# Local attention scores from fp32 tiles of 32 rows, the heads set apart among zeros, in place of 48 rows of bf16 parts

**Profiler page.** How to read it: one execution, slowest core, us unless ns; L and a number is a source line. 1 busy time by engine, 2 the same in 40 slices (tenths; PEclk the granted TensorE clock), 3 DMA queues, 4 the chain that set the end, 5 groups by cost and what they waited for, 6 DMA issues and landing times.

```text
span 489.1 us, 14112 instructions
## 1 busy us (share of the span) xinstructions
PE 404.5 (83%) x5356; PEld 295.6 (60%) x5356; DVE 335.6 (69%) x1122; ACT 175.2 (36%) x378; POOL 115.7 (24%) x182
## 2 busy tenths in 40 slices
PE   3277978996999699969998799959995999875567
PEld 2245724774787368736875487727873677564446
DVE  4844366777787678775887578757876686677454
ACT  1211430542454235432545146414542353333023
POOL 4600030131413231231215041504131310130104
PEclk9999997899999889997999799969998899989579
DMA  4640075015001500070005200340015000000000
GB/s 136 181 137 3 3 97 157 6 26 76 1 14 24 77 2 12 7 83 7 12 0 68 28 8 5 44 52 0 12 22 53 0 13 3 2 1 12 0 1 13
DMA packets 25251, 17.09 MB, mean 35 GB/s; under 512 B 2945, under 2 KB 23937, under 8 KB 25217
## 3 DMA queue, kind: packets, MB, share of 16 engines
q1 hardware_dynamic: 22176, 12.96, 15.6%
q10 hardware_dynamic: 3040, 3.67, 3.6%
HBM read 9.02 MB, written 1.05 MB: 21 GB/s over the span
## 4 chain that ended last, share of the span: by engine, by line
PE 50%; issue 14%; DMA 11%; DVE 10%; SPq 9%; ACT 2%; POOL 2%; DVEq 0%; POOLq 0%; ACTq 0%
DMA K<-parts_s 10%; PE F L891 6%; PE A L714 4%; PE M L859 4%; PE A L691 4%; PE A L711 3%; SPq L266 3%; SPq L271 3%; PE M L818 3%; PE O L733 3%; PE F L859 3%; PE A L686 3%; PE M L860 3%; PE F L860 2%; SPq L295 2%
## 5 line engine op out<-in xcount | busy, mean ns | idle before, releaser
L416 POOL TENSOR_TENSOR inter<-inter,cbs 128x256 f32<-128x256 f32 x64 | 44.8, 726 | 132.9 <-ACT cbs L560 119.2
L384 POOL TENSOR_TENSOR l_ve_s<-l_mv_s,eps 128x2 f32<-128x2 f32 x32 | 8.3, 259 | 209.5 <-DVE l_mv_s L1091 209.5
L686 PE MATMUL A<-mask_s,identb 128*128 128x384 bf16 x64 | 25.9, 404 | 32.2 <-DMA K<-parts_s 29.1
L486 ACT ACTIVATE PT<-A 128x512 f32<-128x512 f32 x64 | 37.3, 594 | 35.4 <-PE A L714 34.7
L1121 DVE TENSOR_REDUCE mx<-A 128x4 f32<-128x384 f32 x64 | 35.5, 555 | 19.6 <-PE A L691 19.2
L891 PE MATMUL F<-md_s,inter 128*128 128x128 f32 x288 | 42.9, 283 | 1.1 <-POOL inter L416 1.0
L891 PEld LDWEIGHTS F<-md_s,inter 128*128 128x128 f32 x288 | 37.5, 191 | 5.8 <-POOL inter L416 3.7
L818 PE MATMUL M<-PG,AT 128*128 128x128 f32 x256 | 37.0, 292 | 0.0
L859 PE MATMUL M<-x4T,mg_s 128*128 128x256 f32 x96 | 36.0, 461 | 0.4 <-DVE inter L1342 0.4
L1096 DVE TENSOR_SCALAR l_xn_s<-x_s,l_mv_s,l_rs_s 128x128 f32<-128x128 f32 x64 | 25.1, 432 | 16.1 <-POOL l_rs_s L387 16.0
L818 PEld LDWEIGHTS M<-PG,AT 128*128 128x128 f32 x256 | 33.6, 205 | 0.5
(11 more groups left out here) (230 smaller groups left out, 890.2 us busy)
## 6 DMA issues: line engine op xcount, KB each, us to landing
Q<-parts_s SPq DMA_DIRECT2D x40, 64.0 KB
K<-parts_s SPq DMA_DIRECT2D x40, 64.0 KB
x_s<-in_x SPq DMA_DIRECT2D x8, 128.0 KB, 6.1
ctxT_s<-in_ctxT SPq DMA_DIRECT2D x8, 128.0 KB, 5.8
ctx_all<-in_ctxT SPq DMA_DIRECT2D x1, 1024.0 KB, 8.0
ctxn<-in_ctx SPq DMA_DIRECT2D x8, 128.0 KB, 5.7
out<-y SPq DMA_DIRECT2D x8, 128.0 KB, 1.9
mg_s<-in_mg SPq DMA_DIRECT2D x1, 576.0 KB, 7.2
```

The costliest lines, as they stand in the source:

```text
L416: pool.tensor_tensor(inter[:, c, :], inter[:, c, :], cbs[:, c % 4, :], ALU.mult)\
L486: nc.scalar.activation(PT[:, n % 2, 8 * (k % 2):8 * (k % 2) + 8, :].rearrange("p h q -> p (h q)"), A[k % 2][:, :], ACT.Exp).then_inc(sem[" ...
L686: pe.matmul(bank[:, 0:HG * KT], identb[:, :], mask_s[:, t:t + 1, :].broadcast_to([P, HG, KT]), start=True, stop=False, skip_group_check=True)
```

**Old kernel.**

| what | value |
|---|---|
| time, median of 3 runs | 491.95 us (490.1 to 498.76) |
| span of the profiled execution | 489.1 us |
| own time of the profiled execution | not given apart from the three runs |
| TensorE busy | 404.5 us, 83% |
| weight loads busy | 295.6 us, 60% |
| VectorE busy | 335.6 us, 69% |
| ScalarE busy | 175.2 us, 36% |
| GpSimd busy | 115.7 us, 24% |
| chain that ended last | PE 50%, issue 14%, DMA 11% (K<-parts_s 10%), DVE 10%, SPq 9% |
| exponential of a bank, 128x512 (L486) | 594 ns each, 64 times |
| maximum of a bank, 128x384 (L1121) | 555 ns each, 64 times |
| GpSimd product 128x256 fp32 (L416) | 726 ns each, 64 times |

**Computes.**

```python
q = split(query @ wq.T + bq) * SCALE        # 16 heads x 8, SCALE = 8 ** -0.5
k = split(key @ wk.T + bk)
# blocks of 64 queries against 128 keys (the block before and their own)
scores = jnp.einsum('bhnrd,bhncd->bhnrc', qb, kc)
band = (c >= r) & (c <= r + 64)
valid = band[None] & ((b_idx > 0) | (c[None] >= 64))
attn = softmax(where(valid, scores, finfo.min), axis=-1)
out = einsum('bhnrc,bhncd->bhnrd', attn, vc)
```

**Change tried.** Fp32 scores on 32-row groups.

Heads are laid out so that 32 partitions hold four heads of width 8 (head-major, no longer width-major). `hm` is a 128x4 matrix of ones and zeros; keys and queries are multiplied by it into four copies (`Kbd`, `Qbd`), each of which keeps one head of every group of four and holds zeros for the others. One fp32 matmul with 32 rows then gives four heads. The splitting, the twelve transfers and the buffers Q, K, qk, rem and parts are gone. Masks and row maxima of the key scores come in through one bf16 matmul of 66 rows (`shift`: a one-hot of the query and two rows of maxima). A unit of work is two groups of four heads and fills both banks; before, a unit filled one. The probabilities have a buffer for every pair of blocks in place of one for every block.

```diff
-COMBOS = [(0, 0), (0, 1), (1, 0), (0, 2), (2, 0), (1, 1)]
-ROWS = len(COMBOS) * D0
+ROWS = WIN + 2
...
-            def split_rem(b):
-
-                have(pool, "qk_sb", b)
-                pool.tensor_tensor(rem[:, :, :], qk[:, :, :], parts[:, 0, :, :], ALU.subtract).then_inc(sem["split_r"], 1)
...
+            def keys_apart(b):
+
+                have(pool, "k_sb", b)
+                have(pool, "s_ps", b - 1)
+                pool.tensor_tensor(Kbd[:, :, WIN:], Kd[:, None, WIN:].broadcast_to([P, HG, S]),
+                                   hm[:, :, None].broadcast_to([P, HG, S]), ALU.mult).then_inc(sem["kbd"], 1)
+
+            def queries_apart(b):
+                have(pool, "q_sb", b)
+                have(pool, "st_ps", b - 1)
+                pool.tensor_tensor(Qbd[:, :, :], Qd[:, None, :].broadcast_to([P, HG, S]),
+                                   hm[:, :, None].broadcast_to([P, HG, S]), ALU.mult).then_inc(sem["qbd"], 1)
```

Row scores on TensorE:

```diff
-                for k in range(first, last):
-                    t, hg = k // 4, k % 4
-                    bank = A[(k + 1) % 2]
...
+                for u in range(first, last):
+                    t, pair = u // 2, u % 2
+                    if u == 0:
+                        have(pe, "kbd", b)
+                        have(pe, "q_sb", b)
                         have(pe, "v_sb", b)
                     else:
-                        have(pe, "rowmax", b, k - 2)
...
+                        have(pe, "rowmax", b, 2 * u - 1)
+                    for i in range(2):
+                        pe.matmul(A[i][:, 0:HG * KT], identb[:, :], mask_s[:, t:t + 1, :].broadcast_to([P, HG, KT]),
+                                  start=True, stop=False, skip_group_check=True)
+                    for j in range(P // QT):
+                        for i in range(2):
+                            rows = slice(32 * (2 * pair + i), 32 * (2 * pair + i) + 32)
                             q0 = P * t + QT * j
...
+                            tile = pe.matmul(A[i][QT * j:QT * j + QT, 0:HG * KT], Qd[rows, q0:q0 + QT],
+                                             Kbd[rows, :, q0:q0 + KT], start=False, stop=True,
+                                             skip_group_check=True)
```

Key scores on TensorE:

```diff
-                if k >= 2:
-                    have(pe, "probs", b, k - 2)
...
+                else:
+                    have(pe, "probs", b, 2 * u - 1)
+                for i in range(2):
+                    g = 2 * (u % 2) + i
...
+                        pe.matmul(A[i][:, cols], mask_t[:, min(n, 1), :], q_, start=(n % 2 == 0), stop=False,
+                                  skip_group_check=True)
+                for n in (2 * pair, 2 * pair + 1):
+                    for i in range(2):
+                        g = 2 * (u % 2) + i
+                        rows = slice(32 * g, 32 * g + 32)
+                        last = pe.matmul(A[i][:, HG * WIN * (n % 2):HG * WIN * (n % 2 + 1)],
+                                         Kd[rows, WIN * n:WIN * n + KEYS], Qbd[rows, :, WIN * n:WIN * n + WIN],
+                                         start=False, stop=True, skip_group_check=True)
```

The order on TensorE, in an iteration and in the experts:

```diff
-                    mix(t - 1, 2, 8)
-                if stage1:
-                    for k in range(2):
-                        key_scores(t, k)
-                if stage2:
-                    mix(t - 1, 8, 12)
...
+                    mix(t - 1, 2, 6)
+                if stage1:
+                    key_scores(t, 0)
+                if stage2:
+                    mix(t - 1, 6, 10)
+                if stage1:
+                    key_scores(t, 1)
+                if stage2:
+                    mix(t - 1, 10, 12)
+                if stage1:
+                    key_scores(t, 2)
                     values(t, 0)
...
                 scores(0)
                 gate_up(b, 2)
+                gate_up(b, 3)
                 scores(1)
-                gate_up(b, 3)
-                scores(2)
                 gate_up(b, 4)
-                scores(3)
                 turn_weights(b)
```

More of the change, by code:

```diff
@@ L92, in layers_kernel @@
         s_rows = ctx.enter_context(nc.semaphore("s_rows"))
+        s_hm = ctx.enter_context(nc.semaphore("s_hm"))
+        s_wqk = ctx.enter_context(nc.semaphore("s_wqk"))
+        s_bqk = ctx.enter_context(nc.semaphore("s_bqk"))
+        s_onehot = ctx.enter_context(nc.semaphore("s_onehot"))
         def have(eng, name, b, k=None):
@@ L104, in layers_kernel @@
         w0 = sb("w0_s", [P, 4, P])
-        wq, wk, wv, wo = (w0[:, i, :] for i in range(4))
+        wv, wo = (w0[:, i, :] for i in (2, 3))
         columns = sb("columns_s", [P, 3 + 4 * HC + 3 * C1])
-        bq, bk, bv = (columns[:, i:i + 1] for i in range(3))
+        bv = columns[:, 2:3]
         cw = columns[:, 3:3 + 3 * HC].rearrange("p (c k) -> p c k", k=3)
@@ L127, in layers_kernel @@
         mask_s = sb("mask_s", [P, T, KT], BF16)
-        mask_t = sb("mask_t", [P, 2, WIN], BF16)
+        mask_t = sb("mask_t", [ROWS, 2, KEYS], BF16)
+        hm = sb("hm", [P, HG])
         denom = sb("denom", [P, HG, HG * D0])
@@ L144, in layers_kernel @@
         xnT = sb("xnT", [P, S])
[L145 to L149, removed]
+        Qd = sb("Qd", [P, S])
+        Kd = sb("Kd", [P, WIN + S])
+        Qbd = sb("Qbd", [P, HG, S])
+        Kbd = sb("Kbd", [P, HG, WIN + S])
+        shift = sb("shift", [ROWS, H0, S], BF16)
         V = sb("V", [P, NB, H0 // HG, HG, HG * D0])
@@ L256, in load_ctx @@
                 sp.dma_start(ctxn[:, :, :], a["ctx"][b].rearrange("(t p) d -> p t d", p=P)).then_inc(sem["ctx_in"], 16)
[L258 to L272, removed]
             def spread_max(b):
                 have(sp, "max_lo", b)
+                have(sp, "st_ps", b - 1)
                 for part in range(2):
-                    sp.dma_start(Q[ROWS + part:ROWS + part + 1, :, :], nhl[:, part, :]).then_inc(sem["max_rows"], 16)
+                    sp.dma_start(shift[WIN + part:WIN + part + 1, :, :], nhl[:, part, :]).then_inc(sem["max_rows"], 16)
             def store(b):
@@ L364, in make_masks @@
                 wait_made(pool, s_fill, FILLS, "mask_t")
[L365 to L370, removed]
+                m_ = mask_t[0:WIN, :, :]
+                step(pool.affine_select(out=m_, in_=m_, compare_op=ALU.is_ge, fill=MASKED, base=0,
+                                        pattern=[[0, 2], [1, KEYS]], channel_multiplier=-1))
+                step(pool.affine_select(out=m_, in_=m_, compare_op=ALU.is_ge, fill=MASKED, base=WIN,
+                                        pattern=[[0, 2], [-1, KEYS]], channel_multiplier=1))
+                m_ = mask_t[0:WIN, 0, :]
+                step(pool.affine_select(out=m_, in_=m_, compare_op=ALU.is_ge, fill=MASKED, base=-WIN,
+                                        pattern=[[1, KEYS]], channel_multiplier=0))
             def make_pick():
@@ L439, in _ @@
             make_masks()
-            split_rem(0)
-            split_low(0)
+            pool.wait_ge(s_hm, 1)
+            keys_apart(0)
+            queries_apart(0)
             make_pick()
@@ L460, in front @@
                 have(act, "qk_ps", b)
[L461 to L474, removed]
-                have(act, "st_ps", b - 1)
-                c = len(COMBOS) - 1
-                dst = Q[D0 * c:D0 * c + D0, :, :] if i == 0 else K[D0 * c:D0 * c + D0, :, WIN:]
-                act.dma_start(dst, parts[:, 1, i, :]).then_inc(sem["qk_rows"], 16)
+                have(act, "st_ps", b - 1)
+                nc.scalar.activation(Kd[:, WIN:], A[1][:, S:2 * S], ACT.Identity, bias=bks[:, :], scale=1.0)\
+                    .then_inc(sem["k_sb"], 1)
+                have(act, "s_ps", b - 1)
+                have(act, "qbd", b - 1)
+                nc.scalar.activation(Qd[:, :], A[1][:, 0:S], ACT.Identity, bias=bqs[:, :], scale=SCALE0)\
+                    .then_inc(sem["q_sb"], 1)
             def exps(b, first, last):
                 for k in range(first, last):
-                    n = k // 2
+                    pair, g = k // 4, k % 4
                     have(act, "st_ps", b, k)
-                    have(act, "pv_ps", b, n - 2) if n >= 2 else have(act, "pv_ps", b - 1, n + 2)
-                    nc.scalar.activation(PT[:, n % 2, 8 * (k % 2):8 * (k % 2) + 8, :].rearrange("p h q -> p (h q)"),
-                                         A[k % 2][:, :], ACT.Exp).then_inc(sem["probs"], 1)
+                    have(act, "pv_ps", b - 1, 2 * pair + 1)
+                    nc.scalar.activation(PT[:, pair, :, HG * g:HG * g + HG, :].rearrange("p n h q -> p n (h q)"),
+                                         A[k % 2][:, :].rearrange("p (n c) -> p n c", n=2), ACT.Exp)\
+                        .then_inc(sem["probs"], 1)
             def ffn_in(b):
@@ L636, in _ @@
             load(act, "l1", L1_LOADS)
[L637 to L640, removed]
+            wait_made(act, s_const, CONSTS, "identb")
+            nc.scalar.activation(shift[0:WIN, :, :].rearrange("r h (n q) -> r (h n) q", q=WIN),
```

(83 more changed lines are left out.)

71 lines of the change are left out of this document (33 added, 38 removed).

**Outcome.** Slower: a run takes 10.8% more time than it did.

| | before | after |
|---|---|---|
| time, median | 493.24 us (4 runs, 490.1 to 498.76) | 552.61 us (4 runs, 543.5 to 557.97) |
| ratio | | 1.108, 95% interval 1.093 to 1.123 |
| profiled execution, time / span | - / 489.1 us | 557.97 / 556.3 us |
| mean granted clock of TensorE | 0.923 | 0.877 |
| the seven steady iterations: length, busy time of TensorE, clock | 359.00 us, 320.02 us, 0.93 | 408.10 us, 356.56 us, 0.89 |

The kernel got 11% slower by the ratio.

What follows compares the result with a forecast made beforehand. TensorE bounds the kernel except where it waits for the twelve spreading transfers before each block's first row scores. 492 - 46 (transfer waits, slow clock) + 9 (fp32 work) + 14 (bank waits) = 469 us, range 452 to 488.

Steps and rivals of the forecast that it cites:

- The product ends well before TensorE arrives.: In place of the transfers: one GpSimd product of 128x1024, some four times 726 ns, done well before TensorE arrives.
- 29 us of idle and 17 us of clock come back.: Before each block's first row scores: 29.1 us of transfer waits, and 17 us of slow TensorE clock behind them, go.
- 1.7 us more of waiting an iteration, 14 us.: In the scores, a unit fills both banks and waits for both reads of the unit before: 14 us more.
- Row groups overlap: 9 us.: In the fp32 score tiles on TensorE, row groups likely overlap, so the added work costs 9 us over eight blocks.
- The slower case: Score tiles on TensorE: row groups don't overlap, fp32 tiles cost 60 us, about 519 us; chance of slower 0.12.

**Why the prediction was wrong.**

The prediction took a gain of 46 us from the removed transfers, charged 9 us for fp32 work and 14 us for waits, and came to 469 us. Measured were 552.61 us. Two steps failed: it let the whole wait for the transfers and the slow clock behind it come back, and it put GpSimd's new products at nothing.

**Main cause.** TensorE now waits for VectorE, on a chain that GpSimd's new products make later, and its clock falls behind these waits and in the key scores. With the products cut to a few columns and the first two row maxima moved ahead in VectorE's routing chain, the changed kernel took 502.18 us, and its ratio to the kernel before fell from 1.108 to 1.016: 45 of the 53 us are there. The first edit alone gave 29 us, the second alone 13. The fp32 work is not the main cause: in that kernel, with all its fp32 tiles, seven iterations took 355.7 us against 359.0 before (and 342.9 before with the transfers cut, so some 13 us are left for the fp32 work and the waits together).

**"The product ends well before TensorE arrives."** That step failed most. The product did end in time, and sooner than counted (1.90 us, not four times 726 ns), though there are two an iteration, one for keys and one for queries, where one was counted. TensorE has no wait for a product in the seven iterations. But the product was set against TensorE's arrival alone, and not against the engine beside it. A normalizing multiply of 128x128 fp32 on VectorE, 0.35 us by itself, lasted 1.93 us when a product ran, twice an iteration; the busy time of all these multiplies rose from 25.1 to 45.8 us and fell back to 25.0 with the products cut. Before the change GpSimd had split the operands with two passes of 1.16 us each, and the multiply averaged the same 432 ns as it does without the products: in the iteration looked at, these passes began at 258.43 and 260.33 us, and the multiplies ran at 257.57 to 258.56 and from 262.94 on. So where a pass falls counts, and not its length alone. The Trainium skill, in "SBUF — State Buffer" (Who interferes with whom), says that the two engines share a port pair, that instructions of VectorE in its two-port modes need it and that whichever engine issues second then blocks for the other's whole instruction; the trace agrees, 1.93 us beside a product of 1.90. (That this multiply runs in such a mode is not shown.)

**"29 us of idle and 17 us of clock come back."** The wait was counted as if nothing else stood behind it. TensorE, 5 us earlier, met the routing chain, in which the maxima that its second unit needs stand at links 16 and 19. Idle before the row scores was 31.1 us after the change, 32.2 before. With the transfers cut in the kernel before, and nothing else, it took 471.0 us: they were worth 25 us by the medians and 29 by the ratio, against the 46 of the sum. The seven iterations' idle time fell by 15.0 us there, not by 29, and their clock rose only from 0.93 to 0.94.

**"1.7 us more of waiting an iteration, 14 us."** The right kind of wait in the wrong place and size. It was counted from the lengths of a reader's two instructions (555 or 594 ns). Key scores waited 7.0 us in all for exponentials; but row scores waited up to 3.49 us a time for maxima, which is the place of an instruction in VectorE's queue, not its length. In the setup, where nothing is interleaved, the lock step can be read from the chain of waits of the changed kernel:

```profile
23.05 0.76 PE A L665 x2
23.81 1.57 PE A L671 x16
25.37 1.01 DVE mx L1119 x2
26.43 0.82 PE A L665 x2
```

Writer and reader take turns, 3.45 us a unit, with tiles as slow as at the lower clock (2.5 us a unit where they ran at the upper one, in the run with both edits), four units for each of the first two batch elements, all on the path that ends last. The setup as a whole lost 17.5 us, of which 13 remained in the run without products and with early maxima.

**"Row groups overlap: 9 us."** The mechanism is right, the size somewhat low. Eight fp32 tiles of 384 columns took 0.88 us, and with the tiles of one bank in a row instead of in turns the kernel took 639.72 us (608.0 at the least). The key scores' overlap was less than full: 1.11 us for the four tiles of a unit, where 3.5 us for four units had been counted, 0.87 each. From start to start at the upper clock a unit of row scores takes 1.22 us with its masks (315.59 to 316.81) and one of key scores 1.60 (287.79 to 289.39), so four of each make 11.3 us against 9.6 before: 14 us over eight elements, not 9.

**The clock, which the prediction counted as a gain only.** Over the seven iterations it fell from 0.93 to 0.89, about 20 of their 49.1 us by the estimate given with the profile (408.1 x 0.11 - 359.0 x 0.07). In an iteration of the changed kernel it fell in the third unit of key scores, which starts at 349.00 us after a gap of 0.53 us, and stayed down with TensorE busy throughout (length, then busy us of PE, PEld, DVE, ACT and POOL, then granted clock, DMA share and GB/s):

```profile
350.50:360.00 9.50, 9.50 (x153) 6.78 (x149) 2.13 (x7) 2.17 (x4) 0.00 (x0) 0.50 0.00 0
```

Filling all 128 rows of the score tiles and leaving the waits as they were brought the clock over the seven iterations to 0.95, but the time to 563.05 us, since the two groups then ran one after the other (1.89 us in place of 1.13 for a unit of key scores). Cutting the products and moving the maxima ahead, with 32 rows, brought it to 0.97, and either of these two alone to 0.93. So the loss doesn't divide between thin tiles and waits: taking away either of them gave all of it back.

**The slower case** was named as row groups that do not overlap, 519 us. The kernel did get slower, for another reason.

**The account.** From 469 us to 546.74 us (the mean that belongs to the ratio of 1.108), 78 us are missing. The term for the transfers was 17 to 21 us too high, the term for the fp32 work 5 too low, and the products and the place of the maxima are 45. That leaves about 10 us, which no run separates; the setup, 13 us longer even without products and with early maxima, is where to look.

**What to carry to other kernels.**

A wait that ends last hides the ones behind it: before its whole length is counted as gain, look up what the engine needs next and where that stands in the other engine's queue, or cut the transfer and measure (25 to 29 us here, where its rows added up to 46). A new instruction on an idle engine is not free because it ends in time; look at which instructions of its neighbour it will run beside. A unit that fills every buffer before its reader may start takes turns with that reader; where the wider unit is needed for tiles to run side by side, the reader's instructions have to be moved up in its queue along with it.

**What the runs showed of the hardware.**

- TensorE's clock can fall to its lower level while the engine is busy without a gap, and stay there: 16.00 of 16.00 us busy at 0.50, in a stretch with key scores of 32 rows, one bank at a time. With 128 rows in the same instructions the clock over seven iterations was 0.99 against 0.83, and the kernel took 500.67 to 503.48 us against 569.97 to 601.91. The Trainium skill, in "TensorE: Matmul & The Clock Gate" (What's actually happening), tells of two levels and of a gate that follows how busy the engine is; the two levels agree, but here an engine that the profile shows busy throughout ran at the lower one, so to be busy by the profile was not enough to keep the upper one.
- Eight fp32 tiles of 32x32, in two row groups taken in turns, took 0.88 us; four, in one row group, took 0.85 us. The order of issue decided whether the second group was nearly free.
- A 128x128 multiply of VectorE took 0.35 us alone and 1.93 us beside a GpSimd product of 1.90 us (mean of all 64: 756 ns, and 432 with the products cut).
